# Three banks for past keys and values, the state product by token and head, and a reordered seam of attention and FFN

### What does this kernel compute?

```python
mod = (silu(c) @ wmod).reshape(4, 6, 1, 256)
sa, ca, ga, sb, cb, gb = mod parts      # ga, gb: sign kept, magnitude at least 0.25
h = layernorm(x) * (1 + ca) + sa
q, k = elu(h @ Wq.T + bq) + 1, elu(h @ Wk.T + bk) + 1;  v = h @ Wv.T + bv
kv_prefix, k_prefix = cumsum of k v^T, cumsum of k      # over the tokens
merged = (q @ kv_prefix) / (q . k_prefix + 1e-6)        # per head
x = x + ga * (merged @ Wo.T + bo)
h = layernorm(x) * (1 + cb) + sb
lin(a, w) = fp4(a) @ fp4(w).T           # blockwise quantised, blocks of 16
x = x + gb * lin(silu(lin(h, w_gate)) * lin(h, w_up), w_down)
```

### What does the change do?

It has five parts.

- Past tiles: keys and values go to three PSUM banks in turn instead of two, and the other jobs of these slots have three banks instead of four. The bias product is written to the third bank and stays there for tile 2; ScalarE copies the bias for tiles 3 to 7, two slots ahead instead of one. The state addition of a past tile is issued a slot later.
- Own tiles: the state part of the numerators, four 128 x 128 products into the feature-by-token layout, becomes two products with 136 columns each, accumulated token by head on the transposed sums. The state tile loses its padding.
- Second normalisation: the negated mean times rstd moves from VectorE to GpSimd.
- Seam: the second tile's FFN input is transposed and split ahead of the first gate and up product, the last output product goes behind the second one, and VectorE does slot 17's attention work behind its FFN work.
- Start: small bias steps change between GpSimd, VectorE and ScalarE; the warm-up matmuls (22 instead of 16) wait for one memset only.

```diff
-BIAS_FROM = 2
-WARM_UP, KEEP_WARM = 16, {"mod": 2, "xT1": 3}
+BIAS_FROM, KV_BANKS = 2, 3
+WARM_UP, KEEP_WARM = 22, {"mod": 2, "xT1": 3}
...
-        common = (2, 3, 6, 7) if s < PAST - 1 else (6, 7)
+        common = (3, 6, 7) if s < PAST - 1 else (6, 7)
         if s == PAST - 1:
 
             common, turn = (2, 3, 0, 6, 7), 0
         for job in order[s]:
-            if job[0] == "kv":
-                bank[job] = job[1] % 2
+            if job[0] in ("kv", "bias"):
+                bank[job] = job[1] % KV_BANKS if job[0] == "kv" else BIAS_FROM
                 continue
             bank[job] = common[turn % len(common)]
             turn += 1
...
-        state = sb("state", [P, 2, SETS, RG, RW])
+        state = sb("state", [P, 2, DC, HPC, VE])
...
+                nc.gpsimd.memset(numT_sb[:, 0, :], 1.0).then_inc(W["warm_ready"], 1)
+                pool.wait_ge(W["warm_ready"], 1)
...
-            def biases_low():
-                pool.wait_ge(W["kvbH_ready"], 1)
-                pool.wait_ge(W["consts"], 7)
-                nc.gpsimd.tensor_tensor(kvb_rest[:], brow[:], kvbH[:], ALU.subtract).then_inc(W["kvb_step"], 1)
-                pool.wait_ge(W["kvb_step"], 1)
-                nc.gpsimd.tensor_scalar(brow[:], kvbH[:], ident[0:2, 0:1], None, ALU.mult).then_inc(W["kvb_step"], 1)
-                nc.gpsimd.tensor_scalar(kvb_rest[:], kvb_rest[:], ident[0:2, 1:2], None, ALU.mult).then_inc(W["kvb_step"], 1)
-                pool.wait_ge(W["kvb_step"], 3)
-                nc.gpsimd.tensor_tensor(kvb_parts[:], kvb_rest[:], brow[:], ALU.add).then_inc(W["kvb_parts_ready"], 1)
...
+                if is_own(s - 3) and (s - 3) % 2:
+                    n = (s - 3 - PAST) // 2
+                    two = slice(2 * n, 2 * n + 2)
+                    pool.wait_ge(S["var1_ready"], n + 1)
+                    nc.gpsimd.tensor_tensor(rstd1[:, two], var_eps1[:], mhalf[:, 0:2], ALU.pow).then_inc(S["rstd1_ready"], 1)
+                    pool.wait_ge(S["rstd1_ready"], n + 1)
+                    nc.gpsimd.tensor_tensor(nmr1[:, two], nmean1[:], rstd1[:, two], ALU.mult).then_inc(S["nmr1_ready"], 1)
...
-                act.wait_ge(S["kpast_ready"], t - 1)
-                if t == BIAS_FROM:
+                act.wait_ge(S["kpast_ready"], t - KV_BANKS + 1)
+                if t == BIAS_FROM + 1:
                     act.wait_ge(W["kvb_rows_ready"], 1)
...
-                if BIAS_FROM <= s + 1 < PAST:
-                    if s + 1 == BIAS_FROM:
-                        bias_rows()
-                    bias_in(s + 1)
                 if s < PAST:
                     past_values(s)
+                if s == 0:
+                    bias_rows()
+                if BIAS_FROM < s + 2 < PAST:
+                    bias_in(s + 2)
...
+                if T == 0:
+                    x_high(1)
...
-                if there(1):
-                    act.wait_ge(F["xT"], T + 2)
-                    after(act, F["gu"], T)
-                    nc.scalar.activation(xqTH[:, (T + 1) % 2], xT_ps[(T + 1) % 2], ACT.Copy).then_inc(F["xTH"], 1)
+                if there(1) and T != 0:
+                    x_high(T + 1)
...
+            def x_high(T):
+                act.wait_ge(F["xT"], T + 1)
+                after(act, F["gu"], T - 1)
+                nc.scalar.activation(xqTH[:, T % 2], xT_ps[T % 2], ACT.Copy).then_inc(F["xTH"], 1)
...
-                if t >= BIAS_FROM:
-                    pe.wait_ge(W["bias_in"], t - BIAS_FROM + 1)
+                if t > BIAS_FROM:
+                    pe.wait_ge(W["bias_in"], t - BIAS_FROM)
...
-                pe.wait_ge(S["state_ready"], u + 1)
...
-                for j in range(SETS):
-                    nc.tensor.matmul(numT[:, j, :], state[:, u % 2, j].rearrange("p r e -> p (r e)"),
-                                     phiT[:, par, j * RG // HPC, k * P:(k + 1) * P],
-                                     start=(j == 0), stop=False, skip_group_check=True)
...
-                                            start=False, stop=(at == HEADS - 1), skip_group_check=True)
+                                            start=True, stop=True)
...
-                    last = nc.tensor.transpose(b[:, j * P:(j + 1) * P], numT_sb[:, j, :], ident[:])
+                    nc.tensor.matmul(b[:, j * P:(j + 1) * P], numT_sb[:, j, :], ident[:], is_transpose=True,
+                                     start=(j == 0), stop=False, skip_group_check=True)
+                pe.wait_ge(S["state_ready"], u + 1)
+                for ch in range(DC):
+                    last = nc.tensor.matmul(numer[:, HPC * ch:HPC * (ch + 1), 0:VE], phi_of(t)[:, ch, :],
+                                            state[:, u % 2, ch].rearrange("p h e -> p (h e)"),
+                                            start=False, stop=(ch == DC - 1), skip_group_check=True)
                 last.then_inc(S["numer_ready"], 1)
...
+                if t >= PAST:
+
+                    pe.wait_ge(S["state_ready"], t - PAST + 1)
...
+            def output_product(t):
+                u = t - PAST
+                b = take(BANK[("y", t)], (S["x1_ready"], u + 1))
+                pe.wait_ge(S["mergedT_ready"], u + 1)
+                if u == 0:
+                    pe.wait_ge(W["wo_ready"], 1)
+                for ch in range(DC):
+                    last = nc.tensor.matmul(b[:, 0:D], mergedT[:, u % 2, ch, :], woT[:, ch, :],
+                                            start=(ch == 0), stop=(ch == DC - 1))
...
+                if 2 <= s <= PAST:
+                    add_state(s - 2)
+                if PAST <= s < TILES:
                     add_state(s - 1)
...
+                if is_own(s - 2) and s <= FFN_SLOT:
+                    output_product(s - 2)
...
+            def turn_x(T):
+                p = T % 2
+                if T < 2:
+                    take(3 * p, None)
+                pe.wait_ge(F["xq"], T + 1)
+                after(pe, F["h"], made(T - 2))
+                for ch in range(DC):
+                    last = nc.tensor.transpose(xT_ps[p][:, ch, :], xq[:, p, ch * P:(ch + 1) * P], ident[:])
...
+                if T == 0:
+                    turn_x(1)
...
+                if T == 1:
+                    output_product(TILES - 1)
+                if there(1) and T != 0:
+                    turn_x(T + 1)
...
-            pe.wait_ge(W["consts"], 7)
             def keep_warm(n):
-                for _ in range(n):
-                    nc.tensor.matmul(banks[:, 7, 0:P], ident[:], causal[:], start=True, stop=True)
-
+                for i in range(n):
+                    nc.tensor.matmul(numT[:, i % SETS, :], numT_sb[:, 0, :], numT_sb[:, 0, :], start=True, stop=True)
+
+            pe.wait_ge(W["warm_ready"], 1)
...
+            def biases_low():
+                dve.wait_ge(W["kvbH_ready"], 1)
+                dve.wait_ge(W["consts"], 7)
+                nc.vector.tensor_tensor(kvb_rest[:], brow[:], kvbH[:], ALU.subtract).then_inc(W["kvb_step"], 1)
+                dve.wait_ge(W["kvb_step"], 1)
+                nc.vector.tensor_scalar(brow[:], kvbH[:], ident[0:2, 0:1], None, ALU.mult).then_inc(W["kvb_step"], 1)
+
+            def bias_parts():
+                dve.wait_ge(W["kvb_step"], 2)
+                nc.vector.scalar_tensor_tensor(out=kvb_parts[:], in0=kvb_rest[:], scalar=ident[0:2, 1:2], in1=brow[:],
+                                               op0=ALU.mult, op1=ALU.add).then_inc(W["kvb_parts_ready"], 1)
 
...
-                    of_chunk = state[:, u % 2].rearrange("p (c j) r e -> p c (j r) e", c=DC)
                     for ch in range(DC):
-                        last = nc.vector.tensor_tensor(of_chunk[:, ch, :, 0:VE], state_sum[:, ch],
+                        last = nc.vector.tensor_tensor(state[:, u % 2, ch], state_sum[:, ch],
...
+                        nc.vector.tensor_scalar(nmean1[:], mv1[:, :, 0], -1.0, None, ALU.mult)
...
-                if is_own(s - 3) and (s - 3) % 2:
-                    n, two = (s - 3 - PAST) // 2 + 1, slice(s - 4 - PAST, s - 2 - PAST)
-                    dve.wait_ge(S["rstd1_ready"], n)
-                    nc.vector.scalar_tensor_tensor(out=nmr1[:, two], in0=mv1[:, :, 0], scalar=-1.0, in1=rstd1[:, two],
-                                                   op0=ALU.mult, op1=ALU.mult).then_inc(S["nmr1_ready"], 1)
...
+                if T == 0:
+                    dve.wait_ge(F["xTH"], 2)
+                    nc.vector.tensor_tensor(xqTL[:, 1], xT_ps[1], xqTH[:, 1], ALU.subtract).then_inc(F["xTL"], 1)
...
-            biases()
             stats(0)
+            biases_low()
             first_norm()
+            bias_parts()
...
-                if s >= 0:
+                if s >= 0 and s != FFN_SLOT + 1:
                     attention(s)
...
+                if s == FFN_SLOT + 1:
+                    attention(s)
```

(54 more changed lines are left out.)

2 lines of the change are left out of this document (removed).

### Where does the old version spend its time?

One profiled execution on the slowest core, in us unless ns is written; L12 is line 12 of the kernel. 1 busy time (PEld: TensorE's weight loads), 2 busy tenths in 40 slices (PEclk: granted clock), 3 DMA queues, 4 the chain that ended last, 5 costly groups with the idle time before them and its releaser, 6 DMA issues.

```text
span 193.1 us, 3469 instructions; the slowest of 8 cores (188.1 to 193.1 us)
## 1 busy us (share of the span) xinstructions
PE 172.0 (89%) x1197; PEld 130.8 (68%) x1197; DVE 140.1 (73%) x349; ACT 101.3 (52%) x205; POOL 113.3 (59%) x160
## 2 busy tenths in 40 slices
PE   2989889999969998999989989698599999999784
PEld 2973555644757854578868868565488887888663
DVE  0479898873778672475877887797598899867871
ACT  2226979789868674362756365415134534333420
POOL 5397462698277846032474897568586876443540
PEclk9999999999996999999999999969969999999999
DMA  5999950000000000000000000000000000000010
GB/s 104 249 301 305 329 194 8 0 0 2 0 0 3 0 3 0 0 3 2 0 5 0 3 0 3 0 0 0 0 2 31 2 27 27 3 27 27 0 54 31
DMA packets 6677, 8.43 MB, mean 44 GB/s; under 512 B 514, under 2 KB 5506, under 8 KB 6660
## 3 DMA queue, kind: packets, MB, share of 16 engines
q1 hardware_dynamic: 6512, 8.19, 14.2%
q10 hardware_dynamic: 148, 0.01, 0.1%
HBM read 7.16 MB, written 1.05 MB: 42 GB/s over the span
## 4 chain that ended last, share of the span: by engine, by line
PE 48%; DVE 22%; ACT 10%; issue 9%; POOL 6%; DMA 3%; ACTq 0%; POOLq 0%; DVEq 0%
PE banks L985 14%; PE banks L1008 7%; PE banks L844 4%; PE banks L871 4%; PE banks L958 3%; DMA brow<-kv_bias 3%; PE banks L896 3%; PE banks L887 2%; ACT ex L617 2%; PE banks L919 2%; ACT ex L622 2%; DVE f_h L1295 2%; DVE f_hmax L1302 2%; POOL rstd L371 2%; ACT f_h L704 2%
## 5 line engine op out<-in xcount | busy, mean ns | idle before, releaser
L985 PE MATMUL banks<-guH,f_xqTH 128*128 128x512 f32 (+1 forms) x48 | 19.4, 404 | 3.2 <-DVE hqTL L1254 2.2
L427 POOL TENSOR_SCALAR_AFFINE_SELECT sT<-sT 128x1024 f32<-128x1024 f32 x8 | 8.8, 1095 | 18.1 <-ACT sT L657 18.0
L985 PE MATMUL banks<-guH,f_xqTL 128*128 128x512 f32 (+1 forms) x48 | 18.9, 393 | 0.0
L985 PE MATMUL banks<-guL,f_xqTH 128*128 128x512 f32 (+1 forms) x48 | 18.8, 391 | 0.0
L1008 PE MATMUL banks<-wdH,hqTH 128*128 128x256 f32 (+1 forms) x48 | 15.6, 324 | 1.8 <-DVE hqTL L1251 1.8
L813 PE MATMUL banks<-wqkv,hT 128*128 128x512 f32 x32 | 15.6, 609 | 1.2 <-ACT banks L599 0.9
L844 PE MATMUL banks<-hT,wqkv 128*128 128x512 f32 x32 | 15.1, 605 | 1.0 <-DVE phiT L1161 0.9
L460 POOL TENSOR_TENSOR f_ha<-f_ha,f_hnsc 128x704 f32<-128x704 f32 (+2 forms) x10 | 11.4, 1149 | 7.3 <-DVE f_ha L1288 7.0
L473 POOL TENSOR_TENSOR f_hv<-f_h,f_hr 128x704 f32<-128x704 f32 (+2 forms) x10 | 11.5, 1149 | 7.2 <-DVE f_hr L1308 7.2
L704 ACT ACTIVATE f_h<-banks 128x704 f32<-128x704 f32 x8 | 6.1, 758 | 17.3 <-PE banks L985 17.3
L1161 DVE SCALAR_TENSOR_TENSOR phiT<-banks,bqk,ex 128x512 f32<-128x512 f32 x8 | 6.0, 751 | 11.6 <-ACT ex L622 11.6
(11 more groups left out here) (172 smaller groups left out, 508.5 us busy)
## 6 DMA issues: line engine op xcount, KB each, us to landing
phiT<-x_first SPq DMA_DIRECT2D x2, 512.0 KB, 8.1
X<-x_own SPq DMA_DIRECT2D x2, 512.0 KB, 11.9
wmod_sb<-wmod SPq DMA_DIRECT2D x1, 1024.0 KB, 13.0
out<-X SPq DMA_DIRECT2D x8, 128.0 KB, 1.7
raw_d<-w_down SPq DMA_DIRECT2D x1, 704.0 KB, 11.4
raw_gu<-w_gate SPq DMA_DIRECT2D x1, 640.0 KB, 10.6
raw_gu<-w_up SPq DMA_DIRECT2D x1, 640.0 KB, 10.9
wmod_sb<-wmod SPq DMA_DIRECT2D x1, 512.0 KB, 7.8
```

What stands on the lines that cost most here:

```text
L427: nc.gpsimd.affine_select(out=b, in_=b, compare_op=ALU.is_ge, fill=0.0, base=0, pattern=[[0, HPC], [1, P]], channel_multiplier=-1).then_in ...
L985: last = nc.tensor.matmul(banks[:, 3 * p + piece, 0:w], x[:, p, kc, :], g[:, kc, lo:lo + w], start=(n == 0), stop=(n == len(products) - 1))
```

### What were the times without the change?

| what | value |
|---|---|
| time, median of 3 runs | 193.18 us (193.07 to 195.5) |
| the profiled execution's own time | 194.89 us |
| its span, slowest core (core 5) | 193.1 us |
| spans of the 8 cores | 188.1 to 193.1 us |
| granted TensorE clock, mean over the span, by core | 0.973 to 1.000 (core 5: 0.973) |
| busy on core 5: TensorE, VectorE, GpSimd, ScalarE | 172.0, 140.1, 113.3, 101.3 us |
| chain that ended last | TensorE 48%, VectorE 22%, ScalarE 10%, issue 9%, GpSimd 6%, DMA 3% |

### What happened to the run time?

Slower: a run takes 0.79% more time than it did.

| what | before | after |
|---|---|---|
| time, median of 20 runs each | 194.95 us (193.07 to 196.17, one at 210.72) | 195.97 us (195.13 to 197.76) |
| ratio to before | | 1.0079 (1.0052 to 1.0107) |
| spans of the 8 cores, profiled execution | 188.1 to 193.1 us, median 191.0 | 191.3 to 194.2 us, median 192.4 |
| granted TensorE clock, mean by core | 0.973 to 1.000 | 0.956 to 0.965 |

A forecast was written before the change was run, and what follows sets the result against it. The prediction took TensorE to bound the kernel ahead of the feed-forward part wherever own tiles overlap. Terms 2.5 + 3.0 + 1.0 + 0.5 = 7.0 us took 193.2 to 186.2; with 0.6 allowed, 186.8 us, range 184.3 to 190.2.

The forecast's parts named there:

- State product, 2.5 us in the own tiles: Own tiles: two products replace 64 matmuls, eight tiles save about 3.2 us, of which 2.5 us were counted.
- Seam, 3.0 us: Seam: second tile's input made early and last output product moved leave TensorE only a 0.4 us transpose, saving 3.0 us.
- a shift moved to GpSimd: Second normalisation: shift computed on GpSimd frees VectorE up to 2 us earlier; 1.0 us counted after backlog and deferred work.
- The deferred VectorE work: Seam: attention work put later on VectorE, which with VectorE's own backlog takes half of a gain of up to 2 us.
- Past tiles, 0.5 us: Past tiles: third bank and bias product left there remove ScalarE's 0.9 us bias copy wait; 0.5 us counted.
- the 0.6 us allowed for three banks and the start: Allowance of 0.6 us for three working banks instead of four and bias steps on VectorE before the first normalisation.
- The strongest way to the other side: Past stage loses its gain to bank waits, deferred VectorE work returns the seam's gain in the next slots: 194.5 us.

The follow-up runs named there:

- both repairs: The changed kernel with the gain columns back in slots 3 to 5 and two PSUM banks exchanged at the seam: 191.93 us, 0.9803 of the kernel before.

### Why was the prediction wrong?

The forecast was 186.8 us, 0.967 of the time before; measured was 195.97 us, a ratio of 1.0079 (1.0052 to 1.0107).

**Main cause.** The change left TensorE idle in two places, and on every core its granted clock fell to half there, 1.2 instead of 2.4 GHz, and stayed low in the full work that followed. On one core it was busy for 1.45 of the 4 us from 68 us on and the clock was 0.61 from 72 to 80 us; it was busy for 1.20 of the 6 us from 130 us on and the clock was 0.80 from 136 to 145 us. With the same waits filled by useless matmuls, and no work moved, the kernel took 191.82 us and 0.984 (0.978 to 0.990) of the kernel before instead of 1.008: the fallen clock cost 2.4%, some 4.7 us. Averaged over the eight cores, 2.0 us of it lie between own tiles 2 and 3 (18.65 to 16.61 us), 2.0 us at the seam of attention and feed-forward part (31.71 to 29.68 us from the first Silu to the fifth), and 0.6 us behind that, where nothing was filled. The Trainium skill, in "TensorE: Matmul & The Clock Gate", Part 1: The HAM clock gate, says that "the default state is throttled, and activity releases the throttle." The traces agree: 1.45 of 4 us busy was followed by a clock of 0.61, 3.83 of 4 us by 1.00. The prediction took TensorE's clock as given and never asked what its sum did to it, though the profiled core of the kernel before had such falls too (0.59 from 126 to 130 us, a product of 5.62 us where the one ahead of it took 3.86).

**The step that wasn't there: the gain columns.** The diff moved four small GpSimd operations, 1.6 us in all, from slot 5 to slot 8, ahead of a low weight part. There GpSimd, then ScalarE's exponentials, then TensorE's projections hang on one another: ScalarE waited 3.5 us for a low weight part in the changed kernel, 1.8 us before, and 2.5 us with the columns put back. The prediction priced nothing of it. With these columns put back alone the kernel took 193.79 us, ratio 0.991 (0.987 to 0.994); with the clock held in both, they cost 1.8 us.

**State product, 2.5 us in the own tiles.** Right in mechanism, too large in size. The groups fell from 8.6 to 5.0 us of TensorE's time. From the mask product of own tile 3 to the first Silu every core took 37.58 us, 1.3 us less than before (38.91); on one core TensorE was busy there for 2.1 us less and idle for 0.8 us more. In the slot where TensorE waits for the first query features, the old product had stood in that wait: the wait grew from 1.1 to 2.1 us. There the saving became idle time. Even with the gain columns back, the clock fell there on six of eight cores.

**Seam, 3.0 us for making the second tile's input early and moving the output product, so that "only a 0.4 us transpose is left", and 1.0 us for a shift moved to GpSimd.** The first step failed. The second gate and up product did begin at once behind the first (125.05 us, after a transpose at 124.92). But what comes next hangs on the first hidden tile, which goes through ScalarE, VectorE and GpSimd: with the banks exchanged TensorE still waited 3.2 us at its transposes. TensorE was done earlier and waited longer. With the clock held, the stretch from the first Silu to the fifth took 29.7 us on every core, 2.0 us less than the 31.7 us of seven of the eight cores before; the prediction counted 4.0 us for the seam. VectorE sets its pace: in the kernel with both repairs the chain that ended last holds nothing but VectorE's instructions and their issue from 119.94 us to past 139.69 us. What VectorE lost there before was a wait of 2.3 us for GpSimd's power, and this wait is gone on every core of the changed kernel, so the shift may have given all of the 2.0 us; no run separates the two moves.

**The deferred VectorE work.** The prediction charged it half of a 2 us gain as backlog. What it did was to hold a PSUM bank: the last output product's sum stood in bank 6 until an addition at 135.09 us, and the next transposes need that bank, a wait of 5.4 us. Exchanging two banks made it 3.2 us. With the clock held, that exchange gave nothing that lasted (29.7 and 29.7 us), as VectorE sets the pace there; with the idle time left empty it gave 1.9 us.

**Past tiles, 0.5 us for a third bank of keys and values.** The wait of 0.9 us for ScalarE's bias copy went, and from the keys of past tile 0 to those of past tile 6 the changed kernel took 1.25 us less than before (24.08 against 25.33). But it lost this again in past tile 7, so that the stretch over all eight took 37.54 us, before 37.39: the step gave nothing. TensorE has two new waits there, 1.7 and 1.6 us, for banks that ScalarE has still to read; with three banks in turn instead of four its transposes and projections come to the banks of these rows. With the gain columns put back the stretch took 36.95 us, 0.4 less than before, with both waits still there. No run takes the waits away, so what they cost stays open; the 0.6 us allowed for three banks and the start can't be checked apart from them.

**The strongest way to the other side** was named as a past stage that loses to bank waits what it gains, and returned VectorE work, 194.5 us. The first half is what the traces show, and the deferred VectorE work did hold a bank. But neither is the main cause, and the way had no word on the clock.

With the gain columns put back, the banks exchanged and the idle time filled the kernel took 189.88 us, 0.9735 (0.969 to 0.978) of before: 5.2 us, where 6.4 were forecast (the sum of 7.0 less 0.6 allowed for losses). That these two are near is in part luck. The seam gave 2.0 of 4.0 us and the state product 1.3 of 2.5 us, and averaged over the cores everything behind the keys of past tile 0 took 4.0 us less (168.9 against 172.9). The rest is the start, which scatters by more than 2 us between cores, and the slowest core, whose time counts: in the profiled execution of the kernel before, it was the one whose clock fell three times.

### What carries over to other kernels?

A change that takes work away from TensorE, or lets it finish earlier, has to be priced with the wait that follows: if another engine's chain ends last there, the saving is idle time, and on this chip idle time in a dense kernel can cost twice, since the clock is then low in the work behind it. So compare the granted clock by stretches, before and after, on all cores, and where a wait can't be removed try a filling that is shorter than the wait: it tells in one run how much of a loss is the clock. And read where the smallest moved operations land: four operations on two elements per partition cost 1.8 us, as they stood ahead of a chain of three engines. A bank taken out of a turn moves every later job to another bank: look whose reader each now waits for.

### What was not expected of the hardware?

- The clock fell on gaps that are short beside the whole. In the kernel with the gain columns back and the banks exchanged, one gap of 2.1 us in front of the projections was followed by it on six of eight cores (5.40 us for eight instructions on one core, 3.70 us on another, with the same gap). A wait of some 1.1 us there, in the kernel before, was followed by a clock of 1.00 from 72 to 80 us on all eight cores; a wait of 1.9 us near 57 us, in the same kernel, was followed by half the clock on four of eight.
- A fall of the clock need not cost time. In the kernel before it fell on two cores at the seam: one took 33.8 us from the first Silu to the fifth, the other 31.7 us, as the six cores without a fall.
- Useless work made the kernel faster: 34 added matmuls of 0.24 us each, 8 us of TensorE's time, took 2.4% off. Twice as many, longer than the waits, raised the clock as well and cost more than it gave: ratio 1.026 (1.018 to 1.035).
